# Handing two more tiles' folds to accumulating DMAs, with the last 16 gathers issued among them

## What was changed

VectorE alone now folds only tiles 0 and 1. Tiles 2 and 3 are folded as tiles 4 to 13 are. Sixteen gathers stay in tiles 0 and 1; the other 16 are issued between the accumulating DMAs, three behind each one: six in tile 2, six in tile 3, four in tile 4. The last steps of tiles 2 and 3, 12 blocks to one, move on VectorE from tiles 3 and 4 to tiles 5 and 6.

```diff
-    BY_DVE, BY_DMA = 4, NT - 2
+    BY_DVE, BY_DMA = 2, NT - 2
...
+            def gather_some(done):
+
+                end = min(done + FOLD_GATHERS, sum(gathers))
+                gather(done, end)
+                return end
+
             gather(0, FIRST_GATHERS)
             done = FIRST_GATHERS
-            for t in range(4):
+            for t in range(BY_DVE):
...
                 n = t - BY_DVE
                 pool.wait_ge(act_scaled, NA * (t + 1))
                 add_in_flight(t, 12, 20, 8, added_once)
-                wanted = min(FOLD_GATHERS, sum(gathers) - done)
-                gather(done, done + wanted)
-                done += wanted
+                done = gather_some(done)
                 pool.wait_ge(dve_read, NV * (t + 1))
                 pool.wait_ge(added_once, 16 * (n + 1))
                 if n:
                     pool.wait_ge(added_twice, 16 * n)
                 add_in_flight(t, 4, 12, 8, added_twice)
+                done = gather_some(done)
```

## The program it belongs to

```
e  = stack of 39 embedding rows a sample, 16 wide            # 1024 x 39 x 16
x1 = relu(einsum('bhd,bmd,shm->bsd', e,  e, W1) + b1)        # 128 maps
x2 = relu(einsum('bhd,bmd,shm->bsd', x1, e, W2) + b2)        # 128 maps
z  = concat([x1.sum(-1), x2.sum(-1), dense])
y  = relu(relu(z @ W_top1 + b_top1) @ W_top2 + b_top2) @ W_top3
```

## The kernel as it stood

| what | value |
|---|---|
| median of 3 runs | 192.33 us (191.71 to 193.19) |
| the profiled execution: its own time, its span | 194.43 us, 192.4 us |
| spans of the 8 cores | 187.6 to 192.4 us |
| TensorE matmul busy | 169.3 us (88%) |
| VectorE busy | 131.7 us (68%) |
| ScalarE busy | 132.2 us (69%) |
| GpSimd busy | 72.9 us (38%) |
| gathers, line 316 | 44, mean 1228 ns |
| accumulating DMAs, line 325 | 21, median 6.0 and 5.7 us from issue to landing |
| the chain that ended last | PE 68%, DVE 12%, ACT 6%, issue 5% |

### One profiled run, no edit

How to read it: one execution, slowest core, us unless ns; L and a number is a source line. 1 busy time by engine, 2 the same in 40 slices (tenths; PEclk the granted TensorE clock), 3 DMA queues, 4 the chain that set the end, 5 groups by cost and what they waited for, 6 DMA issues and landing times.

```text
span 192.4 us, 2514 instructions; the slowest of 8 cores (187.6 to 192.4 us)
## 1 busy us (share of the span) xinstructions
PE 169.3 (88%) x709; PEld 128.4 (67%) x709; DVE 131.7 (68%) x341; ACT 132.2 (69%) x463; POOL 72.9 (38%) x70
## 2 busy tenths in 40 slices
PE   0877569499759999899999999989999989899995
PEld 0655456378536677587787777767877868578464
DVE  0130847465559999998466869398966678998941
ACT  3103149627846769878899897999788999989012
POOL 3877028837788888720311012303033031230000
PEclk9999889759999999999999999999999999999999
DMA  5429285017983582587699938496575946849000
GB/s 91 136 34 364 70 227 107 10 27 105 214 209 30 106 175 35 107 186 148 123 166 203 164 73 169 91 175 121 102 146 95 194 92 131 170 92 175 0 0 0
DMA packets 13349, 23.41 MB, mean 122 GB/s; under 512 B 2724, under 2 KB 9875, under 8 KB 13080
## 3 DMA queue, kind: packets, MB, share of 16 engines
q0 software_dynamic: 4432, 11.35, 33.3%
q1 hardware_dynamic: 8904, 11.91, 27.0%
HBM read 11.67 MB, written 0.57 MB: 64 GB/s over the span
## 4 chain that ended last, share of the span: by engine, by line
PE 68%; DVE 12%; ACT 6%; issue 5%; another core or an unknown queue 3%; DMA 3%; SPq 1%; DVEq 0%; ACTq 0%
PE y_bank L420 17%; PE x_bank L396 15%; PE y_bank L422 15%; PE y_bank L421 15%; DVE scaled L569 4%; ACT scaled L511 3%; DMA w_parts<-in_w 3%; DVE scaled L577 3%; PE y_bank L431 2%; DVE w_raw L577 1%; ACT w_high L526 1%; DVE x_low L640 1%; PE y_bank L488 1%; DVE pairs L240 1%
## 5 line engine op out<-in xcount | busy, mean ns | idle before, releaser
L511 ACT ACTIVATE scaled<-y_bank,x 128x128 f32<-128x128 f32 x324 | 89.4, 399 | 21.1 <-PE y_bank L422 17.0
L420 PE MATMUL y_bank<-w_high,x_low 128*128 128x512 f32 (+1 forms) x160 | 74.8, 467 | 5.6 <-DVE x_low L640 2.6
L316 POOL DMA_INDIRECT emb<-in_table,idx x44 | 54.0, 1228 | 24.0 <-issue 9.7
L421 PE MATMUL y_bank<-w_low,x_high 128*128 128x512 f32 (+1 forms) x160 | 62.7, 392 | 0.0
L422 PE MATMUL y_bank<-w_high,x_high 128*128 128x512 f32 (+1 forms) x160 | 62.6, 391 | 0.0
L569 DVE SCALAR_TENSOR_TENSOR scaled<-y_bank,x,scaled 128x128 f32<-128x128 f32 x144 | 40.1, 345 | 23.9 <-PE y_bank L422 18.9
L420 PEld LDWEIGHTS y_bank<-w_high,x_low 128*128 128x128 f32 x160 | 30.5, 191 | 19.1 <-DVE scaled L569 4.9
L396 PE MATMUL x_bank<-pairs,w_parts 117*128 117x384 f32 (+3 forms) x84 | 33.5, 497 | 8.2 <-DVE pairs L240 6.2
L325 POOL DMA_DIRECT2D scaled<-scaled x17 | 15.6, 991 | 60.9 <-DMA scaled<-scaled 47.6
L421 PEld LDWEIGHTS y_bank<-w_low,x_high 128*128 128x128 f32 x160 | 30.7, 192 | 7.9
L577 DVE TENSOR_TENSOR scaled<-scaled 128x128 f32<-128x128 f32 (+4 forms) x59 | 34.3, 581 | 1.4
(11 more groups left out here) (59 smaller groups left out, 74.3 us busy)
## 6 DMA issues: line engine op xcount, KB each, us to landing
scaled<-scaled POOLq DMA_DIRECT2D x17, 512.0 KB, 6.0
pairs<-circle SPq DMA_DIRECT2D x8, 409.5 KB
w_raw<-in_w SPq DMA_DIRECT2D x2, 1024.0 KB
w_raw<-w_raw POOLq DMA_DIRECT2D x4, 512.0 KB, 5.7
pairs<-circle SPq DMA_DIRECT2D x4, 351.0 KB
wt<-in_W_top SPq DMA_DIRECT2D x2, 512.0 KB
w_parts<-in_w SPq DMA_DIRECT2D x1, 819.0 KB
emb<-in_table,idx POOLq DMA_INDIRECT x44
```

The lines of the kernel that those rows point to most:

```text
L316: pool.indirect_dma_start(emb[:, n * D:(n + 1) * D], None, a["table"], bass.IndirectOffsetOnAxis(ap=idx[:, n:n + 1].bitcast(U32), axis=0)) ...
L420: pe.matmul(dst, low, w2_high[:, cols], start=True, stop=False)
L421: pe.matmul(dst, high, w2_low[:, cols], start=False, stop=False)
L511: ins = act.activation(block_of(t)[:, MB * n + k, :], y_bank[:, q % RING, k * S:(k + 1) * S], ACT.Copy, scale=x0[:, g % 2, u * M + m:u * M ...
```

## On the chip

Slower: a run takes 6.2% more time than it did.

The changed kernel takes 204.4 us (203.86 to 204.75), against 192.76 us for the kernel before in the same comparison: 1.062 times as long, 95% interval 1.054 to 1.070. It is slower, by some 12 us. The spans of the changed kernel's cores in the profiled execution are 194.7 to 202.7 us, and before they were 187.6 to 192.4 us.

What follows compares the result with a forecast made beforehand. The prediction took TensorE to bound the kernel from tile 3 on; 192.33 us less 0.64 us idle in tile 4 plus about 0.6 us in tile 7 gave 192.3 us. It predicted 192.2 us, range 190.3 to 195.0.

Steps and rivals of the forecast that it cites:

- TensorE bounds it from tile 3 on: From 65.1 to 155.5 us TensorE was busy 89.14 of 90.40 us, VectorE 71.22 and ScalarE 77.54.
- the chain would grow longer: GpSimd's chain of accumulating DMAs and gathers lengthens from tile 2 on; no term for it in the summed time.
- The sum, near zero: Whole kernel: 192.33 - 0.64 + 0.6 = 192.3 us, what TensorE wins back in tile 4 nearly lost in tile 7.
- TensorE's idle 0.64 us in tile 4: In tile 4's window, where VectorE folds alone, TensorE can win back only the 0.64 us it idled.
- some 0.6 us behind tile 6: Tile 6 now gets an added fold at a group's end, so about 0.6 us of TensorE idling returns in tile 7.
- some 5: VectorE's load falls by some 5 us: adds of tiles 2 and 3 go, four short ones (2.20 us) return two tiles later.
- The slip of the DMAs, some 4 us: Tile 4's DMAs slip some 4 us, and its fold, at 107.22 us before, finds them only just landed.
- one wait of 5.2 us for a landing: A tile's second DMA waited 5.22 us for the first, so three gathers of 1.23 us hide there.
- The pairs with hardly a microsecond to spare: Fifth group's gathers end about 14 us later; its pairs, wanted at 101.69 us, have them with hardly a microsecond to spare.
- The prediction's way to the other side: Fifth group's pairs 3 us late, VectorE blocks, TensorE's banks fill: 195 us; less weight, slower by over 1% 0.28.
- The gathers behind the second DMA do not hide: In each tile given late gathers, the three behind the first DMA hide in its wait; the three behind the second do not.

## Afterwards

### Why the prediction was wrong

**The main cause.** The accumulating DMAs are one chain: GpSimd issues a tile's second only when its first, and the second of the tile before, have landed. The change gave this chain two more tiles while gathers and pair loads (the sync queue's loads of the shifted rows that VectorE multiplies in pairs) were still under way, and it never caught up. On core 2, the slowest of the changed kernel, tile 5's first DMA was issued at 103.7 us, some 14 us after ScalarE had finished the tile, and at 89.3 us, with the tile just finished, in the kernel before; at tile 13 it was still 8.6 us late. VectorE, in order, then waited for landings: 12.0 us on the slowest core, 3.4 to 10.3 on the others. With every accumulating DMA halved in size (half of what they add left out) and nothing moved, those waits were zero on all cores and the kernel took 193.9 us instead of 204.4. With all gathers issued ahead of the DMAs and the four DMAs of tiles 2 and 3 left out the waits were zero too, and from the end of ScalarE's work on tile 5 to the end cores 4 to 7 took 99.7 us at most, against 98.8 in the kernel before and 108.2 or more in the changed one.

**What bounds the kernel.** The prediction said that TensorE bounds it from tile 3 on. That was true of the kernel before, but it took the busy shares for room everywhere else. GpSimd was 38% busy there and yet its chain was near its limit: after 115 us it waited for nothing but landings on the slowest core, and regained 3.5 us in six tiles. A chain of waits on transfers shows as idle time, not as busy time. This is where it failed: it saw that the chain would grow longer, and put that into the sum as nothing.

**The sum, near zero.** It added up 192.33 us less TensorE's idle 0.64 us in tile 4, plus some 0.6 us behind tile 6. These two terms are right: the hole in tile 4 went, and behind tile 6, which now has a fold, TensorE idled 3.68 of 12.40 us, 3.06 of them for late pairs and 0.62 besides. VectorE in tile 4 fell from 8.83 of 9.00 us to 4.92 of 8.30; over the whole of core 2 its load fell by 3.6 us (131.7 to 128.1), not by some 5. The sum left out the term that decides.

**The slip of the DMAs, some 4 us.** The prediction let tile 4's DMAs slip by some 4 us and land just in time for its fold. This is the step that was mis-sized: on core 2 they slipped by 8.0 and 13.6 us, and the next by 14.4. It had read one wait of 5.2 us for a landing, and two of the tiles' first landings took about 11 us (62.4 to 73.4 us, and 90.5 to 101.3), right behind pair loads and beside them. Tile 4's fold did find its DMAs landed; the price came later, from tile 5's fold on (4.7 us), and the prediction didn't follow the chain that far. Once it runs back to back a tile costs the chain 7.6 to 9.0 us, 8.2 in the mean, against 8.9 us on TensorE. That gives back some 0.7 us a tile, and the last group's pair loads took 5 us at a stroke. In tiles 13 to 15 VectorE folds one tile closer behind, so what lag is left is met once more: waits of 3.75, 2.54 and 0.46 us on the slowest core.

**The pairs with hardly a microsecond to spare.** The prediction had the fifth group's gathers end some 14 us later, and its pairs just in time. On core 2 the gathers ended 15.9 us later (the last was issued at 66.2 us before, at 82.1 now), and the pairs came late on seven of the eight cores, by 0.5 to 3.7 us (3.2 on the slowest). The prediction's way to the other side, 195 us, was built on pairs 3 us late. That happened, but it isn't what makes the 12 us: with the pairs on time and eight more gathers on GpSimd the kernel took 204.39 us, the same. As those gathers made tile 5's first DMA 2.5 us later, what the late pairs add of their own isn't known. They can cost: with VectorE alone folding tiles 0 to 3 and the last 16 gathers late, one wait of 8.2 to 9.3 us for pairs on every core made the kernel 1.052 times as long (1.022 to 1.082) as the kernel before.

**The gathers behind the second DMA do not hide.** They do push the chain, as the prediction said: from 73.4 to 90.5 us each DMA was issued right behind gathers. But moving them isn't a cure. With all gathers ahead of the DMAs the kernel took 206.4 us, since the chain then began at 77 us. With all six of a tile behind its first DMA the cores at full clock took 196.6 us in the mean, against 198.9 in the changed kernel and 189.2 before. So my own first theory, that the gathers among the DMAs were the cause, explains at most a small part.

**The clock.** After VectorE's wait at 171 us TensorE was busy 1.59 of 6.20 us, and for the 5.6 us after that the granted clock was 0.50, 1.2 GHz of 2.4. That made its work 2.8 us longer; that all of it delayed the end isn't shown, since VectorE waited for a landing again until 178.8 us. The Trainium skill, "TensorE: Matmul & The Clock Gate", in its part on the clock gate, says that the array's default is half rate and that idling brings it back there; the trace agrees.

**The account of one core.** Core 2 went from 187.6 us to 202.7 us, 15.1 us. TensorE's holes between 62 and 186 us grew from 2.7 to 13.4 us, which is 10.7; the half-rate stretch adds 2.8. Of the remaining 1.6 us, 1.4 stood already when ScalarE finished tile 0 (42.3 us, 40.9 before), ahead of anything that was changed.

The Trainium skill, "DMA: Bandwidth & Descriptors", under the anatomy of a DMA issued from GpSimd, fits a time of 2.0 us plus the bytes over 436 KB a microsecond. By that a 512 KB DMA would take 3.2 us, an estimate from the page, and the chain would have had ample room. The trace disagrees for an accumulating one within SBUF: 6.0 us from issue to landing in the median of the kernel before, and 5.0 us nearly alone in flight. The measurement decides.

### What to carry to other kernels

Before giving a serial chain of DMAs more work, measure its period (issue to issue) against the period of the engine that bounds the kernel, and see what its issuer waits for: if only for landings, the chain is full or nearly so, however idle the engine looks. Take landing times from a stretch with the same other traffic as where the new ones will run, and count how many tiles a late chain needs to recover the lag. Work taken from an engine whose fullness costs the bounding engine 0.64 us can bring 0.64 us at most.

### What the runs showed of the hardware

Nearly alone in flight (the one before it was issued 2.9 us earlier), an accumulating DMA of 512 KB within SBUF took 5.0 us from its issue to the next that waits for it. The rows are those of the kernel with late gathers and VectorE folding tiles 0 to 3:

```profile
153.53 0.84 POOL L325 DMA_DIRECT2D w_raw<-w_raw  x1 [2.01 <-ACT w_raw L520]
158.56 0.86 POOL L325 DMA_DIRECT2D w_raw<-w_raw  x1 [4.18 <-DMA w_raw<-w_raw]
```

With 256 KB it took 3.8 us (137.18 to 140.98 us with the DMAs halved). From these two, an estimate: 2.6 us fixed and some 210 KB a microsecond. Once the chain is late, a tile's second DMA and the next tile's first are issued 0.5 us apart, and a step takes 7.6 to 9.0 us for the two: being late doesn't make the chain much faster than on time. Beside pair loads from another queue the step took 9 to 14 us (9.3 us from 103.61 on core 3 of the changed kernel, 14.1 us from 105.56 on core 0 with six gathers behind the first DMA). The Trainium skill, "DMA: Bandwidth & Descriptors", in "SWDGE vs HWDGE vs iDMA", says that each DMA engine takes turns between the queues of both kinds of descriptor generation; the stretched landings agree, but no run separates this from plain sharing of bandwidth.
